# Graph-attention block on 8 cores: first products in other PSUM banks, the sum of tiles 4 and 5 as an identity product, calls reordered

## Chip, cores and metric

One Trainium2 chip, all eight cores. Each core works on an eighth of the batch by itself, and the cores exchange nothing. The metric is the device time of the slowest core in microseconds, median of several runs.

## What is computed

A two-layer dense graph attention network with a feed-forward part, then a residual and a layer norm. x is 128 graphs of 64 nodes with 256 features, in fp32; there are 4 heads of 256, and the code is cut to what matters:

```python
def _gat_heads(x, adj, W, a):
    Wh = jnp.einsum('bnf,hfo->bhno', x, W)
    f1 = jnp.einsum('bhno,ho->bhn', Wh, a[:, :O])
    f2 = jnp.einsum('bhno,ho->bhn', Wh, a[:, O:])
    e = f1[:, :, :, None] + f2[:, :, None, :]
    e = jnp.where(e > 0, e, LEAKY_ALPHA * e)
    e = jnp.where(adj[None, None] > 0, e, NEG_INF)
    attn = jax.nn.softmax(e, axis=-1)
    return jnp.einsum('bhnm,bhmo->bhno', attn, Wh)
...
h = jax.nn.elu(_gat_heads(enc_inputs, adj, W_heads, a_heads))
h = jnp.transpose(h, (0, 2, 1, 3)).reshape(B, N, -1)
out = jax.nn.elu(_gat_heads(h, adj, W_out[None], a_out[None])[:, 0])
ffn = jnp.maximum(out @ w1 + b1, 0.0) @ w2 + b2
y = ffn + out
mu = jnp.mean(y, axis=-1, keepdims=True)
var = jnp.var(y, axis=-1, keepdims=True)
return (y - mu) / jnp.sqrt(var + LN_EPS) * ln_gamma + ln_beta
...
x = _layernorm(x + _L0_gnn_ref(x, adj, ...), axis=-1)
```

## The kernel before

A core has 16 graphs, 1024 rows, which lie in 8 tiles of 128 rows (two graphs each). Two tiles make a chunk, so there are 4 chunks, c = 0 to 3. The program is written engine by engine: each engine has a fixed list of calls, written out by hand at the end of its block, and waits on semaphores inside the calls. There is no planner at run time, so a call that waits holds all calls behind it on its engine.

**Score weights and scores.** VectorE splits the attention rows into a_hi and a_lo (L733, L735). TensorE spreads each row over all partitions with products against columns of an identity (a_spread, L1179) into PSUM banks 0, 1 and 2, one for each of heads 0 to 2; VectorE multiplies them with the weights and sums (score_weights_v, L751). score_weights_last does head 3 on TensorE. From these, score_terms(c) (L1203) makes f1 and f2 of a chunk, f_copy brings them out, spread_f2 and score_spread (L1221 to L1226) build the scores of a unit of one or two tiles, and VectorE and ScalarE do the softmax of each unit.

**First layer.** Large products are split in three: a high part rounded to fp32r (made by ScalarE copies, L405), and a low rest made by subtraction on GpSimd (w_low L295, wo_low L300, x_low L307, h_low L327) or VectorE (xt_low L832, y_low L842). Chunk 0 goes products first (first_product(h), L1249 to L1251, into XW_BANKS, copied by xw_copy, then first_attend, L1264). Chunks 1 to 3 go attention first (attend, L1278, then head_high and head_low, L1289 to L1297). elu is h_exps, h_ramp (ScalarE) and h_finish (VectorE); h_high and h_low split the result. project_high and project_low (L1316 to L1322) multiply by the second layer's weights.

**Second layer, by runs.** RUNS are tiles 0-1, 2-3, 4-5, 6 and 7, called run 0 to 4. For each run: w_copy, score_sum_2 (g1 and g2), spread_g2 (L852), score_spread_2 (L1341), scores_2, maxima_2, exp_2, att2_transpose (L1349), pt2_copy, attend_2 (L1358), o_exps, o_minimum, o_finish, out_transpose (L1367), ot_copy, ffn_in (L1383), relu (L569 or L574), ffn_out (L1405). GpSimd adds b2 to the result (add_b2, L336). For runs 0 to 2, VectorE adds this to the feed-forward product (add_out, L929); for runs 3 and 4, where SUM_ON_PE is true, an identity product puts it into the bank ahead of ffn_out (ffn_add, L1395), and the statistics read PSUM. Two layer norms follow (stats L907, join L915, eps L922, gamma_1 L953, residual_1 L966, norm_act on ScalarE L545 or norm_2 on VectorE L997), then each run goes out by its own DMA from SyncE's queue.

**Order around the change.** TensorE begins with fillers, warm_early and warm_scores (L1413, L1419), products of a constant block that nothing reads: 5 calls ahead of a_spread, 4 behind it, one behind first_product(2). In this kernel an fp32 product shows as two records. first_product(0) writes bank 0, which a_spread filled, so it waits for score_weights_v(0). a_spread waits for a_lo, since it goes high, low by head:

```python
                pe.wait_ge(arow_lo, 1)
                for h in range(HD - 1):
                    for a in (a_hi, a_lo):
...
                if h < HD - 1:
                    pe.wait_ge(scorew_out, h + 1)
                else:
                    pe.wait_ge(xw_out, 1)
...
            def add_out(j):
                r = run_tiles(j)

                dve.wait_ge(ff_done, j + 1)
                dve.wait_ge(ob_done, j + 1)
```

## Time and profile before

| | us |
|---|---|
| runs of the kernel, as shown | 109.26, 109.2, 110.78 (median 109.26) |
| profiled execution, span of its slowest core (core 1) | 108.1 |
| spans of the other cores in the same execution | 106.3 to 106.8 |
| median run less that span | 1.2 |

The profile is one execution. For the profiled execution only the span is given, from the slowest core's first instruction to its last; what lies around it is taken as the 1.2 us between the median run and the span. PE is TensorE, PEld its weight loads, DVE VectorE, ACT ScalarE, POOL GpSimd. A timeline row has the start and the length in microseconds from the core's own start, then engine, line, operation, tiles and form, the number of records merged into it, and in brackets the idle time of the engine before it with what ended it. The ends of matrix products are modelled, so the distance of two starts says more than a length.

### The profile page before, as it was taken

What the parts mean: (1) busy time and instruction counts of PE and PEld (TensorE: products, weight loads), DVE (VectorE), ACT (ScalarE), POOL (GpSimd) and SP (SyncE); (2) the same over time, 40 slices, a digit from 0 to 9 for tenths busy, and PEclk for the clock granted to TensorE, in tenths of its full rate; (3) what the DMA queues carried; (4) which work ended last, traced back from release to release, by engine and by line L of the source; (5) the groups of instructions that cost most, each with busy time, mean ns of one, the idle gap of its engine ahead of it and who ended that gap; (6) DMA issues with size and microseconds to landing.
All of it is one profiled execution on the core that took longest, in us unless ns stands there. A gap on an engine that the chain in (4) does not pass through costs nothing. (4 is left out here: it accounts for less than half of the span.)

```text
span 108.1 us, 2085 instructions; the slowest of 8 cores (106.3 to 108.1 us)
## 1 busy us (share of the span) xinstructions
PE 98.5 (91%) x702; PEld 91.1 (84%) x702; DVE 82.9 (77%) x247; ACT 79.7 (74%) x168; POOL 57.8 (53%) x51
## 2 busy tenths in 40 slices
PE   4599999999999999999999999999999999899600
PEld 4599996999699999799999999999999998669300
DVE  3469347986899779799693599793997789987991
ACT  4244329799998989899359999878798766838860
POOL 4064406439789899659403559952078771056000
PEclk9999999999999999999999999999999999999995
DMA  2989999997000000000000000000000002000025
GB/s 33 263 165 331 262 314 318 329 356 297 24 0 6 3 0 0 0 6 0 0 0 0 0 0 6 0 0 0 0 9 3 0 0 100 0 0 0 6 108 183
DMA packets 3195, 8.44 MB, mean 78 GB/s; under 512 B 360, under 2 KB 624, under 8 KB 2928
## 3 DMA queue, kind: packets, MB, share of 16 engines
q1 hardware_dynamic: 3168, 8.29, 24.9%
q8 instruction: 6, 0.10, 0.4%
q14 instruction: 5, 0.04, 0.1%
q10 hardware_dynamic: 16, 0.01, 0.1%
HBM read 7.25 MB, written 1.05 MB: 77 GB/s over the span
## 5 line engine op out<-in xcount | busy, mean ns | idle before, releaser
L327 POOL TENSOR_TENSOR h_lo<-h_full,h_hi 128x512 fp32r<-128x512 f32 x16 | 21.1, 1324 | 18.9 <-ACT h_hi L405 17.5
L1316 PE MATMUL ps<-Wo_hi,h_hi 128*128 128x256 f32 x64 | 17.0, 292 | 0.2 <-ACT h_hi L405 0.2
L1317 PE MATMUL ps<-Wo_lo,h_hi 128*128 128x256 f32 x64 | 16.3, 282 | 0.0
L1289 PE MATMUL ps<-Y_hi,W_hi 128*128 128x256 f32 x48 | 12.7, 292 | 0.0
L1316 PEld LDWEIGHTS ps<-Wo_hi,h_hi 128*128 128x128 f32 x64 | 12.1, 188 | 0.4 <-issue 0.4
L847 DVE SCALAR_TENSOR_TENSOR h_full<-h_full,ps 128x512 f32<-128x512 f32 x16 | 10.8, 683 | 2.0 <-ACT h_full L485 1.7
L1290 PE MATMUL ps<-Y_hi,W_lo 128*128 128x256 f32 x48 | 12.2, 281 | 0.0
L1317 PEld LDWEIGHTS ps<-Wo_lo,h_hi 128*128 128x128 f32 x64 | 12.1, 189 | 0.1
L1322 PE MATMUL ps<-Wo_hi,h_lo 128*128 128x256 f32 x64 | 11.8, 289 | 0.0
L480 ACT ACTIVATE h_full<-ps 128x512 f32<-128x512 f32 x16 | 9.4, 595 | 3.1 <-PE ps L1297 3.0
L485 ACT ACTIVATE h_full<-h_full,ones 128x512 f32<-128x512 f32 x16 | 11.4, 721 | 0.2
L405 ACT ACTIVATE h_hi<-h_full 128x512 fp32r<-128x512 f32 x16 | 9.9, 624 | 0.4 <-DVE h_full L847 0.4
L300 POOL TENSOR_TENSOR Wo_lo<-place_Wo,Wo_hi 128x512 fp32r<-128x512 f32 x4 | 5.2, 1288 | 8.7 <-ACT Wo_hi L405 8.7
L1322 PEld LDWEIGHTS ps<-Wo_hi,h_lo 128*128 128x128 f32 x64 | 9.4, 189 | 0.1
L1289 PEld LDWEIGHTS ps<-Y_hi,W_hi 128*128 128x128 f32 x48 | 9.0, 188 | 0.1
L1290 PEld LDWEIGHTS ps<-Y_hi,W_lo 128*128 128x128 f32 x48 | 9.1, 189 | 0.1
L842 DVE TENSOR_TENSOR Y_lo<-ps,Y_hi 128x1024 fp32r<-128x1024 f32 x6 | 7.3, 1222 | 1.2 <-ACT Y_hi L405 1.2
L1405 PE MATMUL ps<-w_sb,place_W 128*128 128x256 f32 x32 | 8.0, 388 | 0.1
L1383 PE MATMUL ps<-place_xT,w_sb 128*128 128x256 f32 (+1 forms) x40 | 7.9, 340 | 0.0
L1297 PE MATMUL ps<-Y_lo,W_hi 128*128 128x256 f32 x48 | 7.8, 285 | 0.0
L307 POOL TENSOR_TENSOR x_lo<-place_x,x_hi 128x1024 fp32r<-128x1024 f32 x3 | 7.6, 2535 | 0.0
L295 POOL TENSOR_TENSOR W_lo<-place_W,W_hi 128x512 fp32r<-128x512 f32 x4 | 4.3, 1090 | 6.0 <-ACT W_hi L405 6.0
(141 smaller groups left out, 287.4 us busy)
## 6 DMA issues: line engine op xcount, KB each, us to landing
place_x<-in_x_nodes SPq DMA_DIRECT2D x3, 512.0 KB, 13.2
place_xT<-in_x_cols SPq DMA_DIRECT2D x4, 256.0 KB, 9.3
place_Wo<-in_W_out SPq DMA_DIRECT2D x1, 1024.0 KB, 10.1
xr<-in_x_rows SPq DMA_DIRECT2D x1, 1024.0 KB, 18.1
place_W<-in_W SPq DMA_DIRECT2D x3, 256.0 KB, 5.4
out<-xr SPq DMA_DIRECT2D x3, 256.0 KB, 2.0
w_sb<-in_w SPq DMA_DIRECT2D x1, 512.0 KB, 13.9
rows_sb<-in_rows SPq DMA_DIRECT2D x1, 384.0 KB, 14.3
```

The source lines that it names most:

```text
L327: g_.tensor_sub(h_lo[:, h], h_full[:, h], h_hi[:, h].bitcast(F32)).then_inc(h_lo_s, 1)
L405: return s_.activation(dst, src, ACT.Copy)
L480: s_.activation(h_full[:, h], ps[:, h], ACT.Exp).then_inc(h_exp, 1)
L485: s_.activation(h_full[:, h], h_full[:, h], ACT.Relu, bias=ones[:, 0:1], scale=-1.0).then_inc(h_min, 1)
L847: v_.scalar_tensor_tensor(h_full[:, h], h_full[:, h], -1.0, ps[:, h], ALU.mult, ALU.max).then_inc(h_elu, 1)
L1289: mm(place, W_hi[:, h, ft, o], Y_hi[:, ft, h], start=ft == 0 and ot == 0, stop=False)
L1290: mm(place, W_lo[:, h, ft, o], Y_hi[:, ft, h], start=False, stop=False)
L1316: mm(place, h_hi[:, h, n], Wo_hi[:, h * OT + i], start=h == 0 and i == 0, stop=False)
L1317: mm(place, h_hi[:, h, n], Wo_lo[:, h * OT + i], start=False, stop=False)
L1322: ins = mm(ps[:, 4 + t, 0:WC], h_lo[:, h, n], Wo_hi[:, h * OT + i], start=False, stop=h == HD - 1 and i == OT - 1)
L1383: ins = mm(h1_place(j, ft), w1_sb[:, ot, ft * P:(ft + 1) * P], oT[:, r, ot], start=ot == 0, stop=ot == OT - 1)
L1405: ins = mm(ps[:, FFN_BANKS[j], i * O:(i + 1) * O], h1[:, t, ft], w2_sb[:, ft], start=ft == 0 and not SUM_ON_PE[j], stop=ft == FT - 1)
```

## The change

It has five kinds of edits.

1. Banks: XW_BANKS become (3, 0, 1, 2), so first_product(0) writes a bank that a_spread does not use and waits only for its operands; first_product(h) waits for the score weights of head h - 1; score_terms(2) and (3), in bank 3, wait for its copy. All fillers go to bank 5 (warm_scores is gone): 6 calls ahead of a_spread, 4 behind it, one behind first_product(0), none behind first_product(2).
2. a_spread does all six high products first, behind a wait for a_hi alone, then the six low ones.
3. SUM_ON_PE is true for run 2 as well (tiles 4 and 5): ffn_add(2) puts the sum of two tiles, 512 columns, into bank 3 ahead of attend_2(3), and add_out(2) is gone. H1_SPLIT keeps the old meaning for the split of h1. Banks of runs 3 and 4 move, with waits to match.
4. GpSimd's zeros() goes from behind wo_low(0) to the beginning, and xt_low of VectorE ahead of score_weights_v(0).
5. The call lists of all four engines are reordered throughout; what each call does is as before. The beginning and the end of the lists are shown.

```diff
-H1_BANKS, FFN_BANKS = ((7, 7), (7, 7), (6, 6), (1, 2), (4, 5)), (7, 7, 6, 3, 2)
-SUM_ON_PE = (False, False, False, True, True)
+H1_BANKS, FFN_BANKS = ((7, 7), (7, 7), (6, 6), (1, 2), (4, 6)), (7, 7, 3, 5, 2)
+SUM_ON_PE, H1_SPLIT = (False, False, True, True, True), (False, False, False, True, True)
...
-        XW_BANKS = (0, 1, 2, 0)
+        XW_BANKS = (3, 0, 1, 2)
...
-            return sum(FT if SUM_ON_PE[i] else 1 for i in range(j)) + (ft + 1 if SUM_ON_PE[j] else 1)
+            return sum(FT if H1_SPLIT[i] else 1 for i in range(j)) + (ft + 1 if H1_SPLIT[j] else 1)
...
-            return ps[:, H1_BANKS[j][ft], 0:n] if SUM_ON_PE[j] else ps[:, H1_BANKS[j][ft], ft * n:(ft + 1) * n]
+            return ps[:, H1_BANKS[j][ft], 0:n] if H1_SPLIT[j] else ps[:, H1_BANKS[j][ft], ft * n:(ft + 1) * n]
...
             constants()
+            zeros()
             w_low(0)
             w_low(1)
             w_low(2)
             w_low(3)
             wo_low(0)
-            zeros()
+            spread_late_f2(3)
             wo_low(1)
-            spread_late_f2(3)
             x_low(1)
             h_low(0, 0)
             wo_low(2)
+            wo_low(3)
             h_low(0, 1)
             h_low(0, 2)
+            h_low(0, 3)
             less_max(3)
-            wo_low(3)
-            h_low(0, 3)
...
             w_high(0)
             xt_high()
             w_high(1)
+            xw_copy(0)
+            score_weights_copy()
             w_high(2)
             w_high(3)
-            xw_copy(0)
-            score_weights_copy()
             xw_copy(1)
             scores_low(0)
             wo_high(0)
             scores_low(1)
             exp_1(0)
             exp_1(1)
+            xw_copy(2)
+            wo_high(1)
             x_high(1)
             pt_copy()
-            xw_copy(2)
-            wo_high(1)
-            xw_copy(3)
             exp_1(2)
             wo_high(2)
+            wo_high(3)
+            xw_copy(3)
...
             w_copy(3, 0)
-            norm_act(0)
             ot_copy(2)
+            scores_2(3)
             w_copy(3, 1)
-            scores_2(3)
             exp_2(3)
             pt2_copy(3)
             relu(2)
             scores_2(4)
             o_exps(3)
             exp_2(4)
+            norm_act(0)
             pt2_copy(4)
             ot_copy(3)
             o_exps(4)
...
             warm_root()
             relu(4)
             root_1(3)
+            root_2(2)
             norm_act(1)
-            root_2(2)
             root_1(4)
+            root_2(3)
             norm_act(2)
-            root_2(3)
             root_2(4)
...
-                return lambda t: ps[:, FFN_BANKS[j], 0:O] if SUM_ON_PE[j] else z_all[:, t]
+                return lambda t: ps[:, FFN_BANKS[j], (t - RUNS[j][0]) * O:(t - RUNS[j][0] + 1) * O] if SUM_ON_PE[j] else z_all[:, t]
...
             mask()
+            xt_low()
             score_weights_v(0)
-            xt_low()
             score_weights_v(1)
...
-            eps_1(1)
             o_finish(2)
             score_sum_2(3, 0, 1)
+            spread_g2(3)
+            shift_2(0)
+            eps_1(1)
             score_sum_2(3, 0, 0)
-            spread_g2(3)
-            gamma_1(1)
             maxima_2(3)
             score_sum_2(3, 1, 1)
+            spread_g2(4)
+            sums_2(3)
+            gamma_1(1)
+            inverse_z2(3)
+            score_sum_2(3, 1, 0)
             residual_1(1)
-            sums_2(3)
-            spread_g2(4)
-            score_sum_2(3, 1, 0)
-            inverse_z2(3)
+            maxima_2(4)
             stats_2(1)
-            maxima_2(4)
+            o_minimum(3)
             join_2(1)
-            o_minimum(3)
+            eps_2(1)
             o_finish(3)
             sums_2(4)
-            eps_2(1)
-            add_out(2)
             inverse_z2(4)
             stats_1(2)
...
             gamma_1(2)
+            residual_1(2)
             stats_1(3)
-            residual_1(2)
             join_1(3)
             stats_2(2)
             gamma_1(3)
             inverse_v1(3)
+            join_2(2)
+            residual_1(3)
             stats_1(4)
-            join_2(2)
+            stats_2(3)
             join_1(4)
-            residual_1(3)
             inverse_v2(2)
+            join_2(3)
             gamma_1(4)
+            inverse_v1(4)
             shift_2(2)
-            inverse_v1(4)
-            stats_2(3)
             residual_1(4)
-            join_2(3)
             stats_2(4)
+            inverse_v2(3)
             join_2(4)
-            inverse_v2(3)
             norm_2(3)
             inverse_v2(4)
             norm_2(4)
...
                 pe.wait_ge(s_const_v, 3)
+                pe.wait_ge(arow_hi, 1)
+                for h in range(HD - 1):
+                    for w in range(2):
+                        j = h * 2 + w
+                        mm(ps[:, h, w * O:(w + 1) * O], pick[:, j:j + 1].broadcast_to([P, P]), a_hi, start=w == 0, stop=False)
                 pe.wait_ge(arow_lo, 1)
                 for h in range(HD - 1):
-                    for a in (a_hi, a_lo):
-                        for w in range(2):
-                            j = h * 2 + w
-                            ins = mm(ps[:, h, w * O:(w + 1) * O], pick[:, j:j + 1].broadcast_to([P, P]), a, start=a is a_hi and w == 0,
-                                     stop=a is a_lo and w == 1)
+                    for w in range(2):
+                        j = h * 2 + w
+                        ins = mm(ps[:, h, w * O:(w + 1) * O], pick[:, j:j + 1].broadcast_to([P, P]), a_lo, start=False, stop=w == 1)
                     ins.then_inc(arow_done, 1)
...
                     pe.wait_ge(scorew_last_out, 1)
+                if TERM_BANKS[c] == XW_BANKS[0]:
+                    pe.wait_ge(xw_out, 1)
                 pe.wait_ge(s_xt[c], 16)
...
                 pe.wait_ge(wsplit_lo, h + 1)
                 pe.wait_ge(xt0_lo_s, 1)
-                if h < HD - 1:
-                    pe.wait_ge(scorew_out, h + 1)
-                else:
-                    pe.wait_ge(xw_out, 1)
+                if h:
+
+                    pe.wait_ge(scorew_out, h)
...
-                pe.wait_ge(xw_out, HD if h == 0 else h + 1)
+
+                pe.wait_ge(xw_out, min(h + 2, HD))
...
                     pe.wait_ge(g1_out, TILES)
                     pe.wait_ge(g2_out, TILES)
+                    pe.wait_ge(h1_relu, h1_count(2, 0))
                 for ft in range(FT):
                     for ot in range(OT):
                         ins = mm(h1_place(j, ft), w1_sb[:, ot, ft * P:(ft + 1) * P], oT[:, r, ot], start=ot == 0, stop=ot == OT - 1)
-                    if SUM_ON_PE[j] or ft == FT - 1:
+                    if H1_SPLIT[j] or ft == FT - 1:
                         ins.then_inc(h1_done, 1)
 
             def ffn_add(j):
 
                 pe.wait_ge(ob_done, j + 1)
 
-                if j == 3:
+                if j == 2:
                     pe.wait_ge(h_elu, HD * CHUNKS)
+                elif j == 3:
+                    pe.wait_ge(g1_out, TILES)
+                    pe.wait_ge(g2_out, TILES)
+                    pe.wait_ge(w_out[1], TILES // T)
                 else:
                     pe.wait_ge(h1_relu, h1_count(3, 1))
-                mm(ps[:, FFN_BANKS[j], 0:O], ident, o_b2[:, RUNS[j][0]], start=True, stop=False)
+                r = run_tiles(j)
+                mm(ps[:, FFN_BANKS[j], 0:RUNS[j][1] * O], ident, o_b2[:, r].rearrange("p t o -> p (t o)"), start=True, stop=False)
 
             def ffn_out(j):
                 r = run_tiles(j)
-                if not SUM_ON_PE[j]:
+                if not H1_SPLIT[j]:
                     pe.wait_ge(h1_relu, h1_count(j, 0))
                 for i, t in enumerate(range(r.start, r.stop)):
                     for ft in range(FT):
-                        if SUM_ON_PE[j]:
+                        if H1_SPLIT[j]:
                             pe.wait_ge(h1_relu, h1_count(j, ft))
                         ins = mm(ps[:, FFN_BANKS[j], i * O:(i + 1) * O], h1[:, t, ft], w2_sb[:, ft], start=ft == 0 and not SUM_ON_PE[j],
-                                 stop=ft == FT - 1)
+                                 stop=ft == FT - 1 and (t == r.stop - 1 or not SUM_ON_PE[j]))
                 ins.then_inc(ff_done, 1)
 
             def warm_early(n):
...
             warm_early(1)
-            warm_scores(1)
-            warm_scores(1)
+            warm_early(1)
+            warm_early(1)
+            warm_early(1)
             warm_early(1)
             warm_early(1)
             a_spread()
             warm_early(1)
             warm_early(1)
             warm_early(1)
-            warm_scores(1)
+            warm_early(1)
             first_product(0)
+            warm_early(1)
             score_weights_last()
             first_product(1)
             score_terms(0)
...
             score_spread(1)
             score_spread(2)
             first_product(2)
-            warm_scores(1)
             score_terms(2)
+            score_terms(3)
             att_transpose(0)
+            att_transpose(1)
             first_product(3)
-            att_transpose(1)
-            score_terms(3)
-            first_attend(0, 1)
             first_attend(0, 0)
             first_attend(1, 0)
+            first_attend(0, 1)
             first_attend(1, 1)
+            first_attend(0, 3)
+            att_transpose(2)
+            score_spread(3)
             first_attend(0, 2)
             first_attend(1, 2)
-            att_transpose(2)
-            first_attend(0, 3)
-            score_spread(3)
+            project_high(0, 0, 0)
             first_attend(1, 3)
-            project_high(0, 0, 0)
+            attend(1, 0, 0)
             project_high(0, 1, 0)
-            attend(1, 0, 0)
-            project_low(0, 1, 0)
+            attend(1, 1, 0)
             project_low(0, 0, 0)
-            attend(1, 1, 0)
+            project_high(0, 1, 1)
             attend(1, 0, 1)
             project_high(0, 0, 1)
-            project_high(0, 1, 1)
+            project_high(0, 0, 2)
             project_high(0, 1, 2)
+            project_low(0, 1, 0)
+            project_low(0, 1, 1)
             attend(1, 1, 1)
...
             project_high(3, 1, 3)
-            project_low(3, 1, 2)
+            score_spread_2(3)
             project_low(3, 1, 3)
-            score_spread_2(3)
             ffn_in(2)
             att2_transpose(3)
             score_spread_2(4)
+            ffn_add(2)
             attend_2(3)
             ffn_out(2)
```

## Rows read from the trace of the kernel before

**Rows 1.** The page, part 1, slowest core: busy us (share), instructions
```profile
...
PE 98.5 (91%) x702; PEld 91.1 (84%) x702; DVE 82.9 (77%) x247; ACT 79.7 (74%) x168; POOL 57.8 (53%) x51
...
```

**Rows 2.** The cores: span of each, mean granted clock
```profile
...
core 1: 108.1 us, clock 0.987
...
core 3: 106.5 us, clock 0.990
...
core 6: 106.8 us, clock 0.988
...
```

**Rows 3.** Stages of core 1: length, busy us of each engine (records), PEclk, DMA
```profile
...
10.00:30.00 20.00, 19.80 (x151) 17.82 (x150) 14.12 (x39) 14.98 (x34) 11.20 (x9) 1.00 0.83 268
30.00:90.00 60.00, 60.00 (x465) 57.83 (x464) 48.66 (x115) 50.14 (x101) 40.11 (x29) 1.00 0.01 2
...
```

**Rows 4.** Timeline, core 1, 4 to 15 us: start, length, engine, what [idle before]
```profile
...
4.11 0.28 DVE L733 CAST a_hi<-a_sb 8x256 fp32r<-8x256 f32 x1 [1.88 <-DMA a_sb<-in_a_rows]
...
4.99 0.77 PE L1179 MATMUL ps<-a_hi,pick 128*128 128x256 f32 x2 [1.08 <-DVE mask L739]
...
5.43 0.63 ACT L405 ACTIVATE xT_hi<-place_xT 128x512 fp32r<-128x512 f32 x1
5.50 1.09 POOL L295 TENSOR_TENSOR W_lo<-place_W,W_hi 128x512 fp32r<-128x512 f32 x1 [3.72 <-ACT W_hi L405]
...
7.69 1.48 PE L1413 MATMUL ps<-block_ones 128*128 128x128 f32 x6
...
7.71 1.25 DVE L832 TENSOR_TENSOR xT_lo<-place_xT,xT_hi 128x512 fp32r<-128x512 f32 x1
...
9.25 0.56 PE L1249 MATMUL ps<-W_hi,xT_hi 128*128 128x256 f32 x1
...
11.27 0.41 DVE L751 CUSTOM_DVE_ANT_0 diag<-place_W,ps 128x256 f32<-128x256 f32 x1
...
13.27 1.85 PE L1203 MATMUL ps<-score_w,place_xT 128*128 128x8 f32 x16
...
```

**Rows 5.** Timeline, core 3, 4 to 14 us
```profile
...
4.25 0.76 PE L1179 MATMUL ps<-a_hi,pick 128*128 128x256 f32 x2 [0.35 <-DVE mask L739]
...
6.27 0.83 PE L1413 MATMUL ps<-block_ones 128*128 128x128 f32 x6
...
6.97 0.69 DVE L832 TENSOR_TENSOR xT_lo<-place_xT,xT_hi 128x512 fp32r<-128x512 f32 x1
...
11.57 1.87 PE L1203 MATMUL ps<-score_w,place_xT 128*128 128x8 f32 x16
...
```

**Rows 6.** Timeline, core 1, 30 to 35 us
```profile
...
30.30 1.30 POOL L300 TENSOR_TENSOR Wo_lo<-place_Wo,Wo_hi 128x512 fp32r<-128x512 f32 x1
...
31.91 2.67 POOL L327 TENSOR_TENSOR h_lo<-h_full,h_hi 128x512 fp32r<-128x512 f32 x2 [0.30 <-ACT h_hi L405]
...
34.61 0.87 PE L1322 MATMUL ps<-Wo_hi,h_lo 128*128 128x256 f32 x6
...
```

**Rows 7.** Timeline, core 1, one form at 17 us, then the tail
```profile
...
17.19 1.02 PE L1226 MATMUL ps<-diag,block_ones 128*128 128x512 f32 x2
...
88.04 1.08 ACT L545 ACTIVATE xr<-xr,nm,rs 128x256 f32<-128x256 f32 x2
...
88.24 1.29 POOL L336 TENSOR_TENSOR place_x<-place_x,rows_sb 128x512 f32<-128x512 f32 x1
...
92.24 0.20 PE L1341 MATMUL ps<-mask_b,ident_b 128*128 128x64 bf16 x1 [0.23 <-DVE diag L852]
...
93.24 1.59 PEld L1405 LDWEIGHTS ps<-w_sb,place_W 128*128 128x128 f32 x8 [0.46 <-ACT place_W L569]
...
95.28 0.69 DVE L929 TENSOR_TENSOR z_all<-ps,place_x 128x512 f32<-128x512 f32 x1 [0.34 <-PE ps L1405]
95.39 0.28 ACT L405 ACTIVATE att2T<-ps 128x128 f32<-128x128 f32 x1 [1.00 <-PE ps L1349]
...
99.26 0.43 DVE L907 BATCH_NORM_STATS2 st<-ps 128x6 f32<-128x256 f32 x1 [0.69 <-issue]
...
```

313 lines of the change are left out of this document (153 added, 160 removed).

## Prediction

> **What bounds the kernel now.** I read the page first: TensorE is busy for 91% of the span [rows 1], the others far less. Then the cores [rows 2]: core 1 needs 108.1 us, cores 3 and 6 need 106.5 and 106.8, and the kernel's time is that of the slowest. Then the stages of core 1 [rows 3]: from 10 to 30 us TensorE is busy for 19.80 us, from 30 to 90 us for all 60.00. So the span is three things in a row: how late TensorE's unbroken stream begins, the stream itself, whose work the change leaves as it is up to about 92 us, and a tail of some 15 us in which tiles 6 and 7 pass through a chain of short steps.
>
> The timelines of the beginning say where core 1's 1.6 us come from. On it the rows a reach VectorE late, so a_hi starts at 4.11, the spreading products wait 1.08 us and start at 4.99 [rows 4]; on core 3 they start at 4.25 after 0.35 [rows 5]. After the shorter break, core 3's six filler records take 0.83 us; core 1's six take 1.48 [rows 4, 5]. That is the full clock (2.4 GHz) against half (1.2 GHz), though the granted clock of the window is printed as 1.00. Core 1 then has its first product at 9.25 and the score terms at 13.27, core 3 the terms at 11.57: 1.70 us apart, nearly the 1.6 between their spans. What is lost here is never won back.
>
> **The start, part by part.** (a) One more filler call stands ahead of the spreading products. A call is two records of 0.21 us on the half clock (six records take 1.48 with the last one's end), so 0.43 us. The filler on core 1 then fills most of the 1.08 us. The high products now wait for a_hi alone (4.11 + 0.28 = 4.39), so I start them at about 4.45 instead of 4.99; the low ones need a_lo, some 0.45 later, and six high records (six times 0.21 = 1.3 us) hide it. On core 3 and its like the filler ended near 3.9 and would end near 4.3 by its modelled end, so they gain nothing: from nothing to 0.4 us later.
> (b) Twelve spreading records on the half clock are 2.6 us, 7.0 on core 1; if the clock is full by then, about 6.5 us. The four filler calls behind are 8 records, 0.9 us on the full clock, 1.7 on the half: 7.4 to 8.7.
> (c) The first product no longer waits for the first score weights' bank, only for xT_lo and W_lo. xT_lo moves ahead of score_weights_v(0). xT_hi ends at 5.43 + 0.63 = 6.06 [rows 4]. xT_lo takes 0.69 alone on core 3 [rows 5] and 1.25 on core 1, where it started at 7.71 under a GpSimd subtraction [rows 4]. In its new place the first GpSimd subtraction runs from 5.50 to 6.59 [rows 4]. I take an end at 7.3 (bounds: 6.06 + 0.69 = 6.75, and 6.06 + 1.25 = 7.31).
> The Trainium skill ("SBUF — State Buffer", section "Who interferes with whom") says that a VectorE instruction with two SBUF inputs is held whole while GpSimd reads SBUF. By that rule xT_lo would begin at 6.59 and end at 7.28, which changes the sum by nothing and speaks against expecting 6.75; the trace agrees, as 1.25 of core 1 is the 0.69 and about the time that GpSimd was still busy.
> (d) So the first product starts at 7.4 to 8.0 on core 1 instead of 9.25. From it to the score terms were 4.02 us (13.27 - 9.25); one filler call is added between (0.23 us), one is taken out later behind first_product(2), so the stream holds as much. TensorE would be at the terms at 11.7 to 12.3. VectorE must also have the three score weights. Before, the eight multiply-and-sum instructions of heads 1 and 2 ran from the end of xT_lo (7.71 + 1.25 = 8.96) to the end of the last (11.27 + 0.41 = 11.68): 0.34 each, 1.36 a head. In the new order all three heads follow xT_lo: 7.3 + 3 x 1.36 = 11.4, and some 0.4 from the last to the first term product. I take terms at 12.0: core 1 gains 1.25 us. That brings it to 106.85, among the rest, where core 6 stands at 106.8 [rows 2]. Cores that gain nothing may lose up to 0.4 by (a), most of it hidden behind the score weights. The slowest core is then at 106.9 to 107.0: **-1.1 us**.
> (e) GpSimd's two zero fills move to the idle beginning; first_product(3) waits for fewer copies; xw_copy(0) moves ahead of w_high(2). I cost these at nothing between -0.3 and +0.3: TensorE's stream covers them, and if that cover is gone, a copy of 0.6 us shows.
>
> **The middle.** 60.00 busy of 60 [rows 3]: reordering cannot gain. It can only open gaps. The value is 0, bounds -0.3 and +2.4 (the last rival).
>
> **The tail.** The sum of tiles 4 and 5: add_out(2), 0.69 us of VectorE after a wait of 0.34 [rows 7], goes. In its place TensorE gets one fp32 product of 512 columns, two records; the same form took 1.02 with its end, about 0.43 a record in a stream, so 0.85 us. It stands behind score_spread_2(4) and ahead of attend_2(3). Before, TensorE waited 0.23 us for diag2 of run 4 (until 92.24) and its weight queue 0.46 for relu(2) at 93.24 [rows 7]. spread_g2(4) is now issued ahead of residual_1(1), so the first wait goes and the identity product lies in both, 0.57 to 0.69 us in all: ffn_out(2) starts 0.2 to 0.3 later. Behind it stands att2_transpose(4), for which ScalarE waited 1.00 us until 95.39 [rows 7]; that whole chain of tile 7 moves by 0.3. The wait that the identity product brings is for add_b2(2) on GpSimd: it ran from 88.24 for 1.29 us [rows 7]. Its forerunner inverse_1(1) waits for eps_1(1), which moves behind o_finish(2), a score sum, spread_g2(3) and shift_2(0), an estimated 1.8 us; so the sum is there at 91.3, a microsecond ahead of need; behind a late one would queue attend_2(3), ffn_out(2) and all of run 4. norm_act(0), 1.08 us, moves from 88.04 to between exp_2(4) and pt2_copy(4): the hole of 1.00 there (94.39 to 95.39) hides it but for 0.1, and if exp_2(4) comes 0.4 late with attend_2(3), 0.2 more shows. Cost so far: +0.3 to +0.5. Against it: VectorE waited 0.69 us until 99.26 for tile 6 [rows 7], and residual_1(2) (0.86) now goes there; residual_1(3) and join_2(2) also run before the last tile's statistics. If VectorE is packed from there to its last norm_2, the end comes up to 0.5 earlier. These nearly cancel; bounds -0.5 and +0.5, I take **+0.1**.
>
> **The sum.** -1.1 + 0 + 0.1 = -1.0 us on a span of 108.1, so 107.1. The runs shown had a median of 109.26, 1.2 above the profiled span; I hold that distance: 109.26 - 1.0 = **108.2 us**.
>
> **Rivals.** A: as worked out, 108.2, own range 107.7 to 108.7. Chance 0.45.
> B: the tail gains too, and TensorE's small holes of the first 30 us go (the 0.20 missing in 10 to 30 us [rows 3], and up to 0.3 by (e)). For it: VectorE's hole of 0.69 and the freed 0.69. Against: ffn_out(2) stays behind relu(2). -1.1 - 0.5 - 0.5 = -2.1: 107.1. Chance 0.18.
> C: the late core stays late, or the change does not do what its filler says: the clock is full no sooner than before (about 9 us). Then twelve records from 4.45 end at 7.0, eight filler records at 8.7, the first product starts at 8.75 on the half clock, the terms come at 8.75 + 4.02 + 0.23 = 13.0: -0.3, and with the tail's +0.1, 109.1. The same time results if another core gets its rows or W_hi's input late. For it: core 1's own trace held the half clock some 4 us after restarting. Against: core 3, with a break of 0.35. Chance 0.25.
> D: slower than before. GpSimd becomes what the stream waits for. wo_low(3) now stands ahead of h_low(0, 1). Before, wo_low(2) took 1.30 from 30.30 and h_low(0, 1) began at 31.91, so its result was there near 33.2; TensorE wanted it at 34.61 [rows 6]: 1.4 of slack. Now 1.25 more stands ahead, less the 0.30 it waited, and TensorE comes 0.47 sooner, as attend(1, 1, 1) is behind it: no slack left. Each call of GpSimd that is late beyond that stops the stream one to one. It decides from 1.0 us of stops; with two such calls late (spread_late_f2(3), which now makes wo_low(1) and x_low(1) wait for f_copy(2), and wo_low(3)), 2.4 us: 109.26 - 1.0 + 2.4 = 110.7. Chance 0.12.
>
> **How the numbers follow.** A measurement of this kernel tells about 2% from no change, 2.2 us: under 107.07 is faster, over 111.45 slower. Half of B and a little of A lie below: 0.12. A good third of D lies above: 0.04. The rest, 0.84, is within 2%. The range leaves a little at each end: 106.9 to 110.1.
>
> **What would show it.** Right: all eight spans within 0.6 us of each other; the late core's spreading products start within 0.2 us of the filler's end and of a_hi; its eight filler records behind take 0.9 us, the score terms start by 12.1; 60 of 60 busy from 30 to 90; add_out has two instances; ffn_out(2) starts 0.2 to 0.3 later against the end of ffn_in(2). Wrong: one core still 1.5 us above the rest (C); gaps of TensorE between 28 and 40 us with GpSimd's h_lo as releaser (D); VectorE's last hole gone and the end closer to the last ffn_out by 0.4 or more (B).

## The result and the profile after

The changed kernel takes 110.97 us (median of 4 executions, 110.89 to 111.45) beside 109.75 for the kernel before (4 executions, 109.2 to 110.78). The ratio is 1.017, 95% interval 1.011 to 1.024: slower beyond the noise, though the interval leaves open whether by more than 2%. In the medians it is slower by 1.2 us, where 108.2 was forecast and 110.1 was the top of the range. The profiled execution took 110.96 us, with 108.3 us for its slowest core. All ratios below leave out executions in which some cores ran at a lower granted clock, while medians in us hold every execution, so that a median can lie up to 2% above its ratio (e2 and e13 most).

The page of the changed kernel, part 1, answers to [rows 1]: TensorE is busy for 0.7 us more, two more filler and two more sum records are among its 706 weight loads (702 before), VectorE has 0.9 us less.

```profile
...
PE 99.2 (92%) x703; PEld 91.4 (84%) x706; DVE 82.0 (76%) x247; ACT 80.2 (74%) x168; POOL 57.5 (53%) x51
...
```

The cores (span, granted clock), for [rows 2]. No core stands out above the rest any more, as forecast. But cores 3 and 6, which had 106.5 and 106.8, now have 108.1 and 108.2: the rest got slower. The spans run from 107.1 to 108.3, where all within 0.6 us was forecast.

```profile
...
core 1: 108.0 us, clock 0.991
...
core 3: 108.1 us, clock 0.987
...
core 6: 108.2 us, clock 0.983
...
```

The stage from 30 to 90 us (columns as in [rows 3]), first core 1 of the changed kernel, then core 3, whose score terms start within 0.2 us of each other in both kernels. 59.6 us busy of 60 looks harmless beside 60.00. The count of records in brackets says more: core 3 issued 452 where in the kernel before it issues 458, and six records of 0.12 us are 0.7 us of work.

```profile
...
30.00:90.00 60.00, 59.59 (x452) 56.63 (x452) 45.23 (x111) 48.07 (x96) 36.44 (x27) 1.00 0.01 2
...
```

Core 3, before:

```profile
...
30.00:90.00 60.00, 60.00 (x458) 57.72 (x458) 48.59 (x117) 49.62 (x101) 38.52 (x27) 1.00 0.02 6
...
```

Core 3, after:

```profile
...
30.00:90.00 60.00, 59.60 (x452) 56.64 (x451) 45.22 (x111) 48.07 (x96) 36.47 (x27) 1.00 0.01 2
...
```

The start of core 1, for [rows 4]. The filler now reaches to the spreading products (the last of its 12 records starts at 3.91), these start at 4.06 without a stop, xT_lo starts at 5.73 instead of 7.71 and takes 0.68, the first product starts at 7.68 instead of 9.25, and the score terms at 11.72 instead of 13.27. The 1.6 us of core 1 are gone.

```profile
...
4.06 1.62 PE L1177 MATMUL ps<-a_hi,pick 128*128 128x256 f32 x6
...
5.47 1.48 PE L1182 MATMUL ps<-a_lo,pick 128*128 128x256 f32 x6
5.73 0.68 DVE L832 TENSOR_TENSOR xT_lo<-place_xT,xT_hi 128x512 fp32r<-128x512 f32 x1
...
7.68 0.36 PE L1252 MATMUL ps<-W_hi,xT_hi 128*128 128x256 f32 x1
...
11.72 1.51 PE L1207 MATMUL ps<-score_w,place_xT 128*128 128x8 f32 x13
...
```

But this is no test of a late core, since core 1's rows were not late in this execution. a_hi starts at 3.64 without waiting for a DMA, as on all eight cores (3.64 or 3.65). The rows had come by then. What set the time was VectorE's first two casts. They took 1.78 and 1.76 us beside GpSimd's two zero fills, which the change moved here; before, they took 0.17 and 0.22. Core 1, before:

```profile
...
1.80 0.17 DVE L726 CAST pick<-ident 128x8 fp32r<-128x8 f32 x1 [0.46 <-POOL ident L285]
...
```

Core 1, after:

```profile
...
1.72 0.95 POOL L290 MEMSET att0T<- 128x1024 f32 x1
1.80 1.78 DVE L726 CAST pick<-ident 128x8 fp32r<-128x8 f32 x1 [0.46 <-POOL ident L285]
...
3.64 0.27 DVE L733 CAST a_hi<-a_sb 8x256 fp32r<-8x256 f32 x1
...
```

So on a core whose rows come early, a_hi waits for VectorE: it started at 2.41 to 3.38 on the seven other cores before. Their spreading products started at 3.55 to 4.25 and start at 4.06 now.

The tail of core 1, for [rows 7]. The identity product (L1405, 1.08 with its modelled end) stands between the diagonal products and attend_2(3). ScalarE's 1.00 us of waiting ahead of att2T is gone (95.42, no idle time), and so is VectorE's 0.69 ahead of the statistics (99.47). add_out has no instance for tiles 4 and 5.

```profile
...
91.79 1.08 PE L1405 MATMUL ps<-place_x,ident 128*128 128x512 f32 x2
...
95.31 0.43 DVE L907 BATCH_NORM_STATS2 st<-ps 128x6 f32<-128x256 f32 x1
...
95.42 0.26 ACT L405 ACTIVATE att2T<-ps 128x128 f32<-128x128 f32 x1
...
99.47 0.42 DVE L907 BATCH_NORM_STATS2 st<-ps 128x6 f32<-128x256 f32 x1
...
```

To find where the time goes, I cut TensorE's list at five points ahead of which the two orders hold exactly the same calls, and take the median over the cores of the time at which the next call starts. The first column has the start and sum edits in, but the order of before (experiment e3), so that the calls are the same.

| us since the first score term; next call (before, changed) | order of before | changed | difference |
|---|---|---|---|
| first_attend(1,3), project_high(0,0,0) | 15.03 | 14.87 | -0.16 |
| score_spread_2(0), attend(2,0,0) | 31.52 | 31.34 | -0.18 |
| ffn_in(0), head_high(2,3,1) | 44.75 | 45.30 | +0.55 |
| att2_transpose(2), project_high(3,1,1) | 70.00 | 70.98 | +0.98 |
| ffn_in(2), both | 76.71 | 77.99 | +1.28 |

Behind that, from the last record of project_high to the last of ffn_out, the kernel before takes 12.36 us and the changed one 12.43; from there to VectorE's end 4.50 and 4.10; from there to the end of the span 2.41 and 2.67. From there the tail as a whole is level (-0.07); counted from ffn_in(2), where the table ends, it is 0.1 us longer (18.26 and 18.38). So the reordered middle costs 1.2 to 1.6 us on each of the eight cores, and the rest is nearly level but for core 1's start.

### The profile page after: what moved, and what is told of

Its sections match the earlier page's. It is cut to its first block and busy times, and to the rows that moved or that the text cites. A ratio compares the mean times of both kernels' runs of the same rounds, so it can differ in the third digit from the quotient of the medians.

```text
span 108.2 us, 2094 instructions; the slowest of 8 cores (107.1 to 108.3 us)
## 1 busy us (share of the span) xinstructions
PE 98.7 (91%) x703; PEld 91.1 (84%) x706; DVE 82.3 (76%) x247; ACT 80.0 (74%) x168; POOL 57.5 (53%) x51
## 3 DMA queue, kind: packets, MB, share of 16 engines
HBM read 7.25 MB, written 1.05 MB: 77 GB/s over the span
## 5 line engine op out<-in xcount | busy, mean ns | idle before, releaser
L847 DVE SCALAR_TENSOR_TENSOR h_full<-h_full,ps 128x512 f32<-128x512 f32 x16 | 11.0, 687 | 6.6 <-ACT h_full L485 6.4
L1326 PE MATMUL ps<-Wo_hi,h_lo 128*128 128x256 f32 x64 | 12.3, 292 | 0.0
L336 POOL TENSOR_TENSOR place_x<-place_x,rows_sb 128x512 f32<-128x512 f32 (+1 forms) x5 | 5.3, 1062 | 10.9 <-issue 6.7
L480 ACT ACTIVATE h_full<-ps 128x512 f32<-128x512 f32 x16 | 9.3, 590 | 0.1
L307 POOL TENSOR_TENSOR x_lo<-place_x,x_hi 128x1024 fp32r<-128x1024 f32 x3 | 7.6, 2534 | 0.0
```

The costliest lines, as they stand in the source:

```text
L480: s_.activation(h_full[:, h], ps[:, h], ACT.Exp).then_inc(h_exp, 1)
L847: v_.scalar_tensor_tensor(h_full[:, h], h_full[:, h], -1.0, ps[:, h], ALU.mult, ALU.max).then_inc(h_elu, 1)
L1326: ins = mm(ps[:, 4 + t, 0:WC], h_lo[:, h, n], Wo_hi[:, h * OT + i], start=False, stop=h == HD - 1 and i == OT - 1)
```

## Where TensorE stops

Going through the records, one sees where TensorE falls behind the pace of its own products (a 256-column record every 0.12 us). Between the score terms and ffn_in(2) the kernel before loses 0.7 us in such places and the changed one 2.0 us, and the difference is the 1.3 us of the table. The larger ones of the changed kernel, in order of time, are 0.10 ahead of attend(1,0,0), 0.19 ahead of project_high(0,1,1), 0.53 ahead of head_high(1,0,0), 0.10 ahead of project_high(1,1,1), 0.32 ahead of head_high(2,1,0), 0.19 ahead of att2_transpose(1), 0.16 ahead of head_high(3,0,1) and 0.15 ahead of out_transpose(2). The six cores with a complete set of records have them at the same calls. Where a releaser is named it is VectorE or ScalarE, with an operand that the product reads.

The two orders lose in different places. All of the 0.7 us before is lost ahead of 34 us, with some 0.4 of it ahead of project_high(0,0,0), and this stop the new order avoids. So it is still 0.18 us ahead at attend(2,0,0), although the 0.53 lies in that stretch. The net loss comes behind, from 43 to 90 us, where the old order has no such stop and the new one has five of the eight above: 0.9 us together, of the 1.5 us lost there, and the rest in smaller pieces.

The largest single stop, in the timelines of core 3. The kernel before first:

```profile
...
31.18 1.01 ACT L405 ACTIVATE Y_hi<-ps 128x1024 fp32r<-128x1024 f32 x1
...
32.29 1.22 DVE L842 TENSOR_TENSOR Y_lo<-ps,Y_hi 128x1024 fp32r<-128x1024 f32 x1 [0.22 <-ACT Y_hi L405]
...
32.92 0.87 PE L1322 MATMUL ps<-Wo_hi,h_lo 128*128 128x256 f32 x6
...
33.66 0.36 PE L1289 MATMUL ps<-Y_hi,W_hi 128*128 128x256 f32 x1
...
```

The changed kernel:

```profile
...
30.98 1.00 ACT L405 ACTIVATE Y_hi<-ps 128x1024 fp32r<-128x1024 f32 x1
...
32.09 1.23 DVE L842 TENSOR_TENSOR Y_lo<-ps,Y_hi 128x1024 fp32r<-128x1024 f32 x1 [0.29 <-ACT Y_hi L405]
...
33.46 0.36 PE L1293 MATMUL ps<-Y_hi,W_hi 128*128 128x256 f32 x1 [0.30 <-DVE Y_lo L842]
...
```

VectorE's rest of Y comes at nearly the same time in both (32.29 + 1.22 = 33.51, and 32.09 + 1.23 = 33.32). Before, six h_lo products (L1322, 0.87 us) stand ahead of head_high and cover the wait. In the changed list none of them stands there, attend(1,1,1) is the last call ahead, and TensorE has nothing: [0.30 <-DVE Y_lo]. The releaser is VectorE with Y, not GpSimd with h_lo.

The largest of those behind 43 us, ahead of head_high(2,1,0), has the same form: the rest of Y ends at 46.75 + 1.23 = 47.98, and the product starts at 48.12, 0.3 us behind its pace. Changed kernel, core 3:

```profile
...
46.75 1.23 DVE L842 TENSOR_TENSOR Y_lo<-ps,Y_hi 128x1024 fp32r<-128x1024 f32 x1 [0.30 <-ACT Y_hi L405]
...
48.12 0.36 PE L1293 MATMUL ps<-Y_hi,W_hi 128*128 128x256 f32 x1
...
```

The groups of instructions of core 3 show the same from the other side (columns: busy, mean ns; then the idle time of that engine just before the group, and its releasers). Before:

```profile
...
L847 DVE SCALAR_TENSOR_TENSOR h_full<-h_full,ps 128x512 f32<-128x512 f32 x16 | 10.8, 684 | 2.0 <-ACT h_full L485 1.7
...
L480 ACT ACTIVATE h_full<-ps 128x512 f32<-128x512 f32 x16 | 9.4, 595 | 3.1 <-PE ps L1297 3.0
...
```

After:

```profile
...
L847 DVE SCALAR_TENSOR_TENSOR h_full<-h_full,ps 128x512 f32<-128x512 f32 x16 | 11.0, 688 | 6.9 <-ACT h_full L485 6.6
...
L480 ACT ACTIVATE h_full<-ps 128x512 f32<-128x512 f32 x16 | 9.4, 591 | 0.1
...
```

Before, ScalarE stood 3.1 us waiting for TensorE ahead of h_exps (L480): it was ahead of its work, and I read that as the reserve of the chain. After, 0.1 us is left, and VectorE's h_finish (L847) waits 6.9 us for ScalarE instead of 2.0.

## Experiments

Times stand beside executions of the kernel before on the same chip. "To ffn_in(2)" is the median over the cores, from the first score term to the first record of ffn_in(2): 76.73 in the kernel before, 77.99 in the changed one.

| run | us | ratio (95%) | first product | to ffn_in(2) | last projection to last ffn_out |
|---|---|---|---|---|---|
| before | 109.75 | 1 | 7.59 | 76.73 | 12.36 |
| changed | 110.97 | 1.017 (1.011, 1.024) | 7.39 | 77.99 | 12.43 |
| e1 start only | 110.56 | 1.002 (0.997, 1.008) | 7.31 | 76.73 | 12.36 |
| e2 sum only | 113.79 | 1.016 (0.999, 1.033) | 7.75 | 76.77 | 13.15 |
| e3 start and sum, old order | 110.94 | 1.003 (0.997, 1.008) | 7.57 | 76.71 | 13.15 |
| e4 order only | 114.19 | 1.042 (1.033, 1.051) | 7.58 | 81.19 | 12.48 |
| e5 new tail | 110.17 | 1.010 (1.003, 1.018) | 7.60 | 77.19 | 12.43 |
| e6 new first stretch and tail | 111.64 | 1.021 (1.007, 1.034) | 7.25 | 78.73 | 12.43 |
| e7 new second stretch | 111.26 | one execution | 6.95 | 77.89 | 13.14 |
| e8 new third stretch | 112.02 | one execution | 7.40 | 78.21 | 13.15 |
| e9 late rows, before | 110.87 | 1.016 (1.008, 1.023) | 8.88 | 76.70 | 12.36 |
| e10 late rows, start edits | 110.37 | 1.011 (1.000, 1.022) | 7.94 | 76.75 | 12.36 |
| e11 TensorE's old list alone | 124.94 | 1.144 (1.137, 1.151) | 7.25 | 91.07 | 12.67 |
| e12 five calls moved | 111.94 | 1.024 (1.017, 1.030) | 7.19 | 78.88 | 12.43 |
| e13 seven ready calls moved | 112.39 | 1.011 (0.997, 1.025) | 7.04 | 78.36 | see text |
| e14 old middle, new tail | 109.97 | 1.003 (0.997, 1.008) | 7.38 | 77.40 | 12.67 |
| e15 less_max(3) first | 111.45 | 1.012 (1.007, 1.017) | 7.13 | 79.34 | 12.43 |
| e16 maxima_1(3) too | 112.43 | 1.019 (1.011, 1.028) | 7.25 | 78.15 | 12.43 |
| e17 exp_1(4) later | 112.93 | 1.022 (1.014, 1.029) | 6.98 | 79.71 | 12.43 |
| e18 before, less_max(3) late | 112.83 | 1.017 (1.010, 1.023) | 7.51 | 78.50 | 12.35 |

In e12, e13 and e15 to e17, "to ffn_in(2)" includes cores held up by the collision described under "Two engines, one port".

**Start, sum and order apart (e1 to e4).** e1 has the filler, bank, a_spread, zeros() and xt_low() edits, e2 the sum, e3 both, all with the order of before. e4 has the new order with the old banks and the old sum.

```diff
-        XW_BANKS = (0, 1, 2, 0)
+        XW_BANKS = (3, 0, 1, 2)
...
-SUM_ON_PE = (False, False, False, True, True)
+SUM_ON_PE, H1_SPLIT = (False, False, True, True, True), (False, False, False, True, True)
```

e1. 

> The kernel before with only the edits of the start: XW_BANKS (3, 0, 1, 2), high products of a_spread first, fillers as in the change, zeros() first, xt_low ahead of score_weights_v(0); all other lists old. Theory O (the new order of the calls in the middle opens the stops of TensorE, about 1.7 us on every core): nothing is lost here. From the first score term to the last ffn_out as before, 88.1 us within 0.3, all spans about 106.5, time -1 to 0 us against before. Theory S (the new banks and waits of the start cost it, through first_attend and the copies): the stretch from the terms to the last ffn_out is about 1.7 us longer, time +1.5 us.

e2. 

> The kernel before with only the sum of tiles 4 and 5 as an identity product (SUM_ON_PE for run 2, banks of runs 2 to 4, ffn_add(2) ahead of attend_2(3), add_out(2) gone), all lists else old. Theory O: the identity product lies mostly in TensorE's two waits of the tail; from the last projection to the last ffn_out 12.4 us before, 12.5 to 12.9 here; time 0 to +0.5 us. Theory T (the sum costs the tail): the same stretch is 1 us or more longer, time +1 us or more.

e3. 

> Both structural edits (start and sum) with the old order of all other calls. Theory O: within 0.5 us of the kernel before, that is 1.3 us or more faster than the changed kernel; terms to last projection 75.7 us as before. Theories S or T: as slow as the changed kernel, +1.7 us.

e4. 

> The new order of all four lists, without the edits of the start and without the sum (fillers, zeros and xt_low at their old places, add_out(2) ahead of stats_1(2)). Theory O: terms to last projection 77.4 us as in the changed kernel, 1.7 more than before, time +1.5 to +2 us. Theories S or T: time within 0.5 us of before.

Both edits together with the old order are level with before in time (e3, 1.003), so the order is what costs time. On the core in the middle of the eight the account is less simple. Its span is 106.6 us before, 106.6 in e1, 107.7 in e3 and 108.1 in the changed kernel: the sum edit alone costs it 1.1 us (107.7 in e2), and the new order only 0.4 on top. In the old order the sum brings the last ffn_out 0.79 us later (13.15 against 12.36), and the new tail order takes this back, against the 1.3 us that the new middle costs. What separates the times of e3 and the changed kernel beyond these 0.4 us is the slowest core: 107.8 to 108.5 in the executions of e3 that its ratio counts, 108.3 to 109.7 in the changed kernel. The order alone is worst: with the old banks, where first_attend(0, 0) waits for all four copies, TensorE stops for 2.1 us ahead of it, so this order needs these banks. The sum alone (e2) has only two executions in its ratio, 0.999 to 1.033, and is told by its spans rather than by its time.

**Which stretch of the order (e5 to e8).** With start and sum in, the lists of all four engines are cut at calls ahead of which both orders have the same calls (on TensorE the points of the table above), and one stretch or two are taken from the new one. e7 and e8 have one execution each and are read by their traces alone. e5, for example, is e3 with TensorE's order changed from att2_transpose(2) on:

```diff
             project_high(3, 1, 0)
+            project_high(3, 1, 1)
+            project_low(3, 1, 1)
             att2_transpose(2)
-            project_low(3, 0, 0)
-            project_high(3, 1, 1)
             project_low(3, 0, 1)
-            project_low(3, 1, 1)
...
```

e5. 

> Start and sum edits, old order up to ffn_out(1) (about 81 us), new order of all four lists behind. Theory O (each stretch of the new order costs or gains by itself): middle as before, terms to last projection 75.7 us; last projection to last ffn_out 12.4 instead of 13.15, end of VectorE 4.1 behind it instead of 4.5; spans about 106.5, 0 to -0.5 us against before. Rival P (the tail is only good behind the new middle, whose stops give the other engines time): tail 12.8 us or more, spans 107 or more.

e6. 

> As e5, and the new order also in the first stretch, up to score_spread(4) (about 43 us). Theory O: 0.2 us less than e5 by score_spread(4), kept to the end: spans about 106.3. Rival P: the new first stretch leaves ScalarE, VectorE or GpSimd behind, so that stops of 0.5 us or more come in the old middle; spans 106.9 or more.

e7. 

> Start and sum edits, the new order only from score_spread(4) to att_transpose(4) and its like on the other engines (about 43 to 57 us), old elsewhere. Theory O: this stretch costs 0.7 us by itself (stops ahead of attend(2, 0, 0) and head_high(2, 1, 0)): terms to last projection 76.4 us. Rival P: 75.7, the stops came from what the first stretch left behind.

e8. 

> Start and sum edits, the new order only from about 57 to 81 us, up to ffn_out(1), old elsewhere. Theory O: 0.5 us, terms to last projection 76.2 us. Rival P: 75.7 us.

No single stretch carries the cost. Each mixture pays at its seams as well: e6 stops 0.56 us at score_spread_2(0) and 0.61 at att2_transpose(0), e7 0.93 at ffn_in(0), e8 0.39 at attend(3,0,0) and 0.48 at att2_transpose(2). So what a stretch costs on its own is not measured by them; in the changed kernel itself the cuts of the table say that the new order gains 0.18 up to 31 us and loses 0.73, 0.43 and 0.30 us in the three stretches behind.

**The late core (e9, e10).** On every core the attention rows are made late: their load moves from ScalarE's queue to SyncE's, in the kernel before (e9) and in e1 (e10).

```diff
-            act.dma_start(a_sb, a_rows).then_inc(s_arow, 16)
...
+            sp.dma_start(a_sb, a_rows).then_inc(s_arow, 16)
```

e9. 

> The kernel before with one edit: the load of the attention rows is issued on SyncE's queue behind load_w(0) in place of ScalarE's queue, so that the rows come late on every core, as they did on core 1 of the kernel before. Theory (steps (a) to (d) of the prediction): the filler of before is spent before the spreads can start, so TensorE stops for about 1 us or more ahead of a_spread(); the first product ends at about 9.0 instead of 7.6 us, and the core spans are about 1.3 us longer than before's 106.6 (median of the cores). Rival (the break costs only what the rows are late by): first product about 8.0, spans +0.4.

e10. 

> The same late load of the attention rows with the edits of the start in (more filler, first product in bank 3, spreads of the high parts first), old order after it, no sum change. Theory: the same lateness costs less here, because the filler is spread differently and the first product doesn't wait for the scaled copy: first product ends at 7.5 to 8.2 us, spans at most 0.5 us over those of the start edits without the late load (106.6), so about 1 us shorter than the other late kernel. Rival: the edits of the start do nothing for late rows, and both late kernels have the same spans within 0.3 us. The edit also puts the issue of x's first chunk one DMA issue later on SyncE's queue, the same in both kernels.

Core 3 of e9: a break of 0.91 us, and then each spreading record at half pace; two records from 4.81, the next pair at 5.37.

```profile
...
3.94 0.28 DVE L733 CAST a_hi<-a_sb 8x256 fp32r<-8x256 f32 x1 [1.70 <-DMA a_sb<-in_a_rows]
...
4.81 0.77 PE L1179 MATMUL ps<-a_hi,pick 128*128 128x256 f32 x2 [0.91 <-DVE a_lo L735]
...
8.56 0.37 PE L1249 MATMUL ps<-W_hi,xT_hi 128*128 128x256 f32 x1
...
```

Core 3 of e10, rows as late: six high records in 0.78 us, six low ones in 0.71.

```profile
...
4.34 0.28 DVE L733 CAST a_hi<-a_sb 8x256 fp32r<-8x256 f32 x1 [0.63 <-DMA a_sb<-in_a_rows]
...
4.77 0.94 PE L1178 MATMUL ps<-a_hi,pick 128*128 128x256 f32 x6 [0.44 <-DVE a_hi L733]
...
5.55 0.87 PE L1183 MATMUL ps<-a_lo,pick 128*128 128x256 f32 x6
...
7.58 0.36 PE L1252 MATMUL ps<-W_hi,xT_hi 128*128 128x256 f32 x1 [0.27 <-DVE xT_lo L832]
...
```

Median first product 8.88 and 7.94, median span 107.9 and 107.0: the theory held in the spans, by 0.9 us at the median. In time it is not resolved: 1.016 and 1.011, with intervals that overlap and two executions each.

Core 3 of e10 is the clearest of the eight and not typical. The distance between two starts of filler or spreading records is 0.21 us at first and about 0.12 later, the step between 1.2 and 2.4 GHz, while the granted clock of the stretch is printed as 1.00. In e9 TensorE stands still for 0.68 to 1.36 us ahead of the spreads, and the 0.12 begins only at 7.8 to 11.3 us, on all eight cores. In e10 it stands for 0 to 0.44 us, and the 0.12 begins at 4.7 to 7.3. In the changed kernel, where no core stops there and all start the spreads at 4.06, it begins at 4.6 to 7.4. So the long break comes with the late rise, on all cores, but within a kernel the rise varies by up to 2.8 us for a reason that is open.

Cores that were late by themselves say the same. The four profiled kernels with the old start (before, e2, e4, e18) have four late ones among 32 cores, with a_hi at 3.76 to 4.11 and the first product at 8.9 to 9.3. The fourteen with the new start and the rows in their old queue have none among 112: the latest first product is at 7.98. One of these, core 1 of e17, did get its rows late, a_hi at 4.16, and has its first product at 7.33.

**One engine's list (e11).** TensorE's list of before among the changed lists of the others.

```diff
+            first_attend(0, 1)
             first_attend(0, 0)
             first_attend(1, 0)
-            first_attend(0, 1)
             first_attend(1, 1)
...
```

> The changed kernel with TensorE's calls in the order of before (with the filler of the start and ffn_add(2) where the change has it) and the lists of ScalarE, VectorE and GpSimd as changed. If TensorE's own order opens the 1.4 us between the first score term and the last projection: the stretch takes 75.7 to 76.2 us and the ratio is 1.000 to 1.008. If the orders of the other engines do it: 77.0 us or more, ratio 1.015 or above. If the lists are only good as a pair, it is worse than the changed kernel: over 78 us.

The third outcome, far larger than thought: 14 us more than the changed kernel, with nine stops of 0.5 to 2.5 us. Here the four lists are one schedule.

**Filling TensorE's stops (e12, e13).** e12 moves attend(1,1,1), score_spread_2(0) and three project_low calls; e13 moves seven calls whose operands the trace shows ready.

The first move of each:

```diff
+            attend(1, 1, 1)
             project_high(0, 0, 2)
...
-            attend(1, 1, 1)
             head_high(1, 0, 0)
```

```diff
+            project_low(0, 0, 1)
             head_high(1, 0, 0)
...
-            project_low(0, 0, 1)
```

e12. 

> The changed kernel with five calls of TensorE's list moved back toward their old neighbours: attend(1,1,1) ahead of project_high(0,0,2), score_spread_2(0) ahead of attend(2,0,0), and project_low(1,0,1), (1,1,0) and (1,1,2) ahead of head_high(2,1,0), so that other records stand between a product and the one that needs its split. If the stops ahead of head_high(1,0,0) (0.54 us), attend(2,0,0) (0.40 us) and head_high(2,1,0) (0.34 us) are local to these neighbours, 0.7 to 1.1 us comes back: the stretch from the first score term to the last projection takes 76.0 to 76.5 us and the ratio is 1.005 to 1.010. If a stop filled here opens again further on because another engine sets the pace, the stretch stays at 77.0 to 77.3 us and the ratio at 1.015 to 1.02.

e13. 

> The changed kernel with seven calls of TensorE's list moved ahead of the call that stops, chosen so that the trace of the changed kernel shows their operands written before the stop: project_low(0,0,1) ahead of head_high(1,0,0) (0.53 us stop); project_low(1,0,1) and (1,1,0) ahead of head_high(2,1,0) (0.32 us); project_high(2,1,2) and project_low(2,1,0) ahead of att2_transpose(1) (0.19 us); project_high(2,0,3) ahead of head_high(3,0,1) (0.16 us); project_high(3,1,3) ahead of out_transpose(2) (0.15 us). Theory (the lost time is these stops, each local to its neighbours): 0.8 to 1.0 us comes back, the stretch from the first score term to the last projection takes 76.2 to 76.4 us in place of 77.16. Rival (VectorE and ScalarE in their new order are the pace, and what is filled opens again at the next call that reads them): under 0.3 us comes back, 76.9 us or more.

e12 lost another 0.9 us. Its waits of TensorE, core 3:

```profile
...
PE ps L1280 <- DVE h_full L847: 0.7, 1, 0.7
PE ps L1343 <- DVE diag L852: 0.4, 1, 0.4
```

attend(1,1,1), moved forward, now waits for h_finish(0,3), and score_spread_2(0) for VectorE's diagonal. Neither was ready. In e13 the stop ahead of head_high(1,0,0) shrank from 0.53 to 0.29, and the other four went. But new ones stand at out_transpose(1), 0.4, and at ffn_in(2), 0.4. On the cores without the collision (below) ffn_in(2) starts at 77.79 in e13 and at 77.99 in the changed kernel, from the first score term: 0.2 us came back for 1.1 us of filled stops. The rival holds. (The last-projection column is left open because e13 moves that record.) TensorE's stops are where the lateness shows, and later readers collect it if the earlier ones don't.

**Old middle, new tail (e14).** TensorE's list as in e3, the other engines' as in e5. VectorE's, for example, differs from e3's by this and more of the kind:

```diff
             join_1(1)
             o_minimum(2)
-            eps_1(1)
             o_finish(2)
             score_sum_2(3, 0, 1)
+            spread_g2(3)
+            shift_2(0)
+            eps_1(1)
...
```

> The edits of the start and of the sum with the order of before up to ffn_in(2), and the changed order only behind it (VectorE's behind add_out(1), ScalarE's behind pt2_copy(2)). Theory (the parts are separable and only the middle order costs): first score term to last projection 75.7 to 75.8 us, then 12.43 us to the last ffn_out record, 4.10 us to VectorE's end and 2.5 to 2.7 to the end; the median core span is 106.4 to 106.7 us, the ratio 0.995 to 1.003. Rival (the new tail needs the new order ahead of it): the last ffn_out record comes 12.8 to 13.2 us behind the last projection and the ratio is 1.003 to 1.01.

The ratio is 1.003, the median span 107.4. Neither side held quite: ffn_in(2) is 0.69 us late, since project_low(3,0,3) now stops for 0.48 us where GpSimd's and ScalarE's new order begins ahead of it. No version was faster than the kernel before.

**A wait of ScalarE (e15 to e18).** In the changed kernel less_max(3) on GpSimd stands behind h_low(0,3), and ScalarE is idle for 1.49 us ahead of exp_1(3). Core 3 of the changed kernel:

```profile
...
33.53 1.29 POOL L327 TENSOR_TENSOR h_lo<-h_full,h_hi 128x512 fp32r<-128x512 f32 x1 [0.39 <-ACT h_hi L405]
...
34.78 1.04 POOL L319 TENSOR_TENSOR e_all<-e_all,nmx 128x512 f32<-128x512 f32 x1
...
35.86 0.63 ACT L440 ACTIVATE e_all<-e_all 128x512 f32<-128x512 f32 x1 [1.49 <-POOL e_all L319]
...
```

```diff
             h_low(0, 2)
-            h_low(0, 3)
             less_max(3)
+            h_low(0, 3)
```

That is e15; e16 and e17 move one call more, and e18 is the kernel before with this:

```diff
-            less_max(3)
             wo_low(3)
+            less_max(3)
             h_low(0, 3)
```

e15. 

> The changed kernel with one call of GpSimd's list moved: less_max(3) ahead of h_low(0,3), as in the kernel before. In the changed kernel's trace it runs behind h_low(0,3) from 34.78, and ScalarE stands idle for 1.49 us until exp_1(3) at 35.86 (before: 34.66). Theory G (this wait puts ScalarE about 1 us late, and TensorE's stops behind 43 us follow from it): less_max(3) starts at 33.9, exp_1(3) at about 35.0; the stretch from the first score term to the last projection falls from 77.16 to 76.3 to 76.7 us; h_low(0,3) is ready at 36.3, ahead of project_low(0,0,3) at 37.4, so nothing new stops there. Rival (other waits of ScalarE take the gain up): 77.0 us or more.

e16. 

> As the run before, and on VectorE maxima_1(3) ahead of y_low(1,0) (as in the kernel before), so that less_max(3) can start 0.7 us or more earlier still. exp_1(3) then starts at 34.4, the end of y_high(1,1), but y_low(1,0) ends 0.7 us later and TensorE's stop ahead of head_high(1,0,0) grows from 0.53 to about 1.2 us. Theory G: the second shift of ScalarE brings about what the stop costs, 76.3 to 77.0 us for the stretch. Rival (TensorE's own stop counts in full and ScalarE's lateness for nothing): 77.8 us.

e17. 

> As e15, and on ScalarE exp_1(4) behind o_exps(0), as in the kernel before; in the changed kernel ScalarE stands idle for 0.7 us ahead of exp_1(4) at 52.8. Theory G: 0.2 to 0.4 us less than e15 in the stretch. Rival (ScalarE has slack there): the same as e15 within 0.1 us.

e18. 

> The kernel before with one call of GpSimd's list moved: less_max(3) behind wo_low(3). wo_low(3) waits for Wo_hi until 34.32 there, so less_max(3) ends at about 36.7 instead of 33.9 and exp_1(3) starts some 2.0 us later than its 34.66; h_low(0,3) ends at 37.9, some 0.6 us behind the 37.3 at which TensorE wants it. Theory G: the stretch from the first score term to the last projection grows from 75.72 by 1.0 to 2.0 us, with stops of TensorE between 43 and 60 us where there are none now. Rival (ScalarE's slack of 3.0 us in waits for TensorE's Y products covers it): only the direct stop of 0.6 us or less, 75.7 to 76.3 us.

Theory G, that this wait of ScalarE brings TensorE's later stops, did not hold. In e15 the wait shrinks to 0.7 us, but ScalarE gives the time back at h_hi, where it waited 0.9 in the changed kernel (its waits on core 3 of e15: us in total, times, longest):

```profile
...
ACT h_hi L405 <- DVE h_full L847: 1.8, 2, 1.3
...
ACT e_all L440 <- POOL e_all L319: 0.7, 1, 0.7
...
```

On the cores without the collision ffn_in(2) starts at 78.23 in e15, 78.14 in e16 and 79.53 in e17, all later than 77.99: TensorE's stops at 45 and 48 us stay (0.15 and 0.3 us), and exp_1(4) behind o_exps(0) stops TensorE for 1.2 us at att_transpose(4), so it had no slack there. e18 slows the kernel before by 1.8 us. That is the size which G named (1.0 to 2.0) and more than its rival's 0.6, but it comes through the direct readers only. Core 3 of e18:

```profile
...
34.99 1.04 POOL L319 TENSOR_TENSOR e_all<-e_all,nmx 128x512 f32<-128x512 f32 x1
...
36.07 0.63 ACT L440 ACTIVATE e_all<-e_all 128x512 f32<-128x512 f32 x1 [1.89 <-POOL e_all L319]
...
37.34 0.74 PE L1322 MATMUL ps<-Wo_hi,h_lo 128*128 128x256 f32 x4 [0.44 <-POOL h_lo L327]
...
38.89 0.66 PE L1234 MATMUL ps<-ident,e_all 128*128 128x128 f32 x4 [0.82 <-DVE e_all L821]
...
```

less_max(3) at 34.99 makes exp_1(3) 1.41 us later than the 34.66 of before; TensorE stops for 0.72 us at the h_lo product and 0.98 at att_transpose(3), and nowhere between 43 and 60, where G has its stops.

## Two engines, one port

In the new first stretch some cores are late for a reason of their own. In the profiled executions of the eight kernels that have this stretch (changed, e4, e6, e12, e13, e15 to e17) it is found on 14 of 64 cores, in those of the eleven kernels with the old one on none of 88 (e11, a mixture, is left out). Core 4 of e13, one of the 14:

```profile
...
22.68 2.36 POOL L307 TENSOR_TENSOR x_lo<-place_x,x_hi 128x1024 fp32r<-128x1024 f32 x1
22.86 2.73 DVE L821 TENSOR_TENSOR e_all<-e_all,z 128x512 f32<-128x512 f32 x1
...
25.64 0.66 PE L1238 MATMUL ps<-ident,e_all 128*128 128x128 f32 x4 [1.35 <-DVE e_all L821]
...
```

Core 2 of e13, not one of them:

```profile
...
23.45 0.77 DVE L821 TENSOR_TENSOR e_all<-e_all,z 128x512 f32<-128x512 f32 x1
23.61 2.83 POOL L307 TENSOR_TENSOR x_lo<-place_x,x_hi 128x1024 fp32r<-128x1024 f32 x1
...
24.52 0.60 PE L1238 MATMUL ps<-ident,e_all 128*128 128x128 f32 x4
...
```

Two instructions meet here: scale_1(2) on VectorE (L821, two inputs from SBUF, its result goes to att_transpose(2)) and x_low(1) on GpSimd (L307). On core 2 VectorE is first by 0.16 us: it takes 0.77, and GpSimd 2.83. On core 4 GpSimd is first by 0.18 us: it takes 2.36, and VectorE, held until GpSimd is done at 25.04, ends at 25.59 after 2.73 us. TensorE waits 1.35 us for it. In these rows the one that comes first runs as if alone, and the other is held. The Trainium skill ("SBUF — State Buffer", section "Who interferes with whom") says so: the shared port pair goes to the one that issues first, for its whole instruction. The trace agrees, 2.73 against 0.77 us. GpSimd is first on all 14 cores, by 0.01 to 0.88 us, and VectorE's instruction takes 2.0 to 2.9 us; on the other 50 VectorE is first, and it takes 0.7 to 0.8. The three such cores of e13 reach ffn_in(2) 1.6 to 2.1 us later than its other cores, counted from the first score term, and end 0.4 to 1.2 us later.

In the old order VectorE is first on every one of the 88 cores, by 0.22 to 0.34 us (e3, core 3):

```profile
...
23.63 0.91 DVE L821 TENSOR_TENSOR e_all<-e_all,z 128x512 f32<-128x512 f32 x1
23.95 2.82 POOL L307 TENSOR_TENSOR x_lo<-place_x,x_hi 128x1024 fp32r<-128x1024 f32 x1
...
```

There x_low(1) follows spread_late_f2(3) directly; the change puts wo_low(1) between them and f_copy(2) in another place of VectorE's list, and the lead falls to 0.02 to 0.18 us where it is there at all. The profiled execution of the changed kernel shows no core with the collision, but VectorE is first by as little as 0.04 us on core 0. Two of its three other executions have a slowest core 1.4 us above the median core; that this is the collision is likely and not shown, since they have no trace. No run took the collision out of the changed kernel, so its share in the 1.7% stays open too.

## Why the prediction was wrong, point by point

Two terms of the sum failed, of about the same size: the middle, set to 0, cost 1.3 us, and the -1.1 us of the start shortened the slowest core but not the time. With what the runs show in their place, +0.2 for the start, +1.3 for the middle and +0.1 for the tail, the sum is +1.6 us; measured are +1.2 in the medians and +1.9 by the ratio. The base of the forecast, 109.26, is 0.5 below the 109.75 of the four executions.

**The middle** was set to 0 and measured +1.3. "60.00 busy of 60: reordering cannot gain. It can only open gaps" was right in its sign, and the bounds of -0.3 to +2.4 held the 1.3 us. But 60.00 busy was taken for a stream without stops, and the kernel before does lose 0.7 us in short ones up to 34 us. And the value was set to 0 without going through the new list for readers that come sooner than their operands. For the largest stop three rows would have said it: Y_lo ends at 33.5, six h_lo products cover it, and attend(1,1,1) is now the last call ahead of the reader. They would not have given the sum, since up to 43 us the new order is level or ahead; the same search was needed in the 45 us behind. A full stream has little slack, and each of many moves is a chance to open a gap.

**The start, (a) to (d)**, came out near its numbers on core 1, partly by luck: the terms at 11.72 (12.0 forecast), the first product at 7.68, inside 7.4 to 8.0. But the rows were not late there this time, and xT_hi came 0.76 us sooner, so that xT_lo ended at 6.41, before the early bound of 6.75. That the edits help a core whose rows are late is shown by e9 and e10 and by core 1 of e17. On the median core the first product came 0.2 us sooner (7.59 to 7.39) and the score terms not at all (11.55 and 11.57). Step (e) took the two zero fills for free in an idle beginning; they hold VectorE's first casts for 1.6 us, and since then a_hi starts nowhere before 3.64.

**The distance** between span and time, held at 1.2 us, is where the -1.1 was lost. The 1.2 was the median time of some executions less the slowest span of another. Taken in the same execution it is 1.7 to 2.1 us for the kernel before. In e1 the slowest core has 107.1 us at the median of seven executions, where before has 108.3 as the median of fifteen, so the 1.1 us are there; but the distance is 1.9 to 3.1, and the ratio is 1.002 (0.997 to 1.008), that is +0.2 us. Why is open. The start edits alone do not do it, since e2, without them, has 2.0 and 2.9 and e14, with them and eight even cores, 1.8 to 1.9; the spans begin at each core's own first instruction, and no run shows how the cores start against each other.

**The tail** was right in sum: +0.1 forecast, +0.1 measured from ffn_in(2) on. Its two parts were both too small. From ffn_in(2) to the end the kernel before takes 18.3 us. The sum alone makes that 19.0 (e2) and 19.3 (e3), that is +0.7 to +1.0 where +0.3 to +0.5 was given, and the new tail order brings it back to 18.3 (e5), where up to 0.5 was given. ffn_out(2) itself starts 0.17 us later behind ffn_in(2), near the 0.2 forecast.

**Rivals.** C did not happen: no core was late, here or in the thirteen other kernels with the new start. B: VectorE's holes went and its end is 0.4 us closer to the last ffn_out, as B named, but the output ends 0.26 us later behind it. D's number, 110.7, is near; its mechanism is not what stopped TensorE here: between 28 and 40 us the one releaser named, on all eight cores, is Y_lo, and no matmul waits for h_lo. GpSimd does the harm in another way, by holding VectorE's port on some cores. In the profiled execution (110.96) the span is 1.2 us above the 107.1 forecast, which is the middle, and the distance 2.7 instead of 1.2. In the other three the distance is 1.8 to 1.9 and the slowest core 109.1 to 109.7.

## What to carry to other kernels

Where one engine is busy for the whole of a stretch, a reordering has next to nothing to win there: put the value on the losing side, and look for it by reading, for each product moved forward, when the operand it reads was written before, and how many independent products still stand between. Don't mend such a list on one engine: in this kernel the lists that wait on each other are one schedule, and of eleven runs that mixed or mended them none beat the order of before, and the mends (e12, e13, e15 to e17) gave back 0.2 us at most. And where VectorE's two-input instruction led a long GpSimd one by less than 0.2 us, their order came out otherwise on 14 of 64 cores, and the kernel's time is that of the slowest of eight. Take the distance of a span to the time, too, only from one and the same execution.

## What was not expected of the hardware

- The collision above: whether VectorE is first or GpSimd, by as little as 0.01 us, decides 2 us of VectorE's instruction (2.73 against 0.77).
- Two zero fills of GpSimd (0.95 us each) beside two small casts of VectorE: 1.78 and 1.76 us in place of 0.17 and 0.22, on all cores.
- The time beyond the slowest span varied from 1.7 to 3.3 us, also between executions of one kernel (e1: 1.9 to 3.1).
- A busy TensorE hides stops: 0.40 us less busy in 30 to 90 us on core 3, but six records fewer, 0.7 us of work, and 1.3 us later at ffn_in(2). The modelled ends reach over short stops.
- The granted clock is printed as 1.00 in the stretch in which filler and spreading records come every 0.21 us and then every 0.12. The change to 0.12 came at 4.6 to 7.4 us on cores with the same starts.
